# Inverse-square-distance attention: V made through a transpose, norm squares on VectorE, and the second root over two units

### Which function is being tuned?

```python
x = x + attn(layernorm(x), W_in, b_in, W_out, b_out)     # x: 4 x 4096 x 1024
x = x + layernorm(x) @ sign(W_ffn).T

def attn(X, W_in, b_in, W_out, b_out):                   # 16 heads, Q, K, V, G of 64 each
    Q, K, V, G = split(X @ W_in + b_in)
    dist = sqrt(max(|Q|^2 + |K|^2 - 2 Q K^T, 0))
    W = (EPS + dist) ** -2
    W = W / (EPS + sum(W, axis=-1))
    return (G * (W @ V)) @ W_out + b_out
```

### What was edited?

The weights are split in two tiles (K and Q; V and gate), each loaded as soon as its last reader is done. V is projected like the other groups, by 512-column matmuls into a transposed layout; VectorE evicts it with the bias to `vt`, TensorE turns it by four transposes, and VectorE places it in `Vs`. V and gate groups use both PSUM banks in turn. The squares for the norms move from GpSimd to VectorE, which multiplies `st` with a copy of `st` that TensorE has put in PSUM by a matmul with the identity. In the prologue ScalarE evicts the groups in VectorE's place. The second root works on two units (2048 columns) at once, so ScalarE's order is first, first, third of two. The weighted sum stands eight units behind, the squaring four steps behind in GpSimd's program, and the spliced work starts at unit 3 of a pair and is spread to unit 127.

```diff
-LAG = 7
-SQD = 2
-B0 = 12
+LAG = 8
+SQD = 4
+B0 = 3
...
+    Wkq = at("Wkq", [128, NCH * 256], BF16, o_w)
+    Wvg = at("Wvg", [128, NCH * 256], BF16, o_w + 4096)
...
-                sync.wait_ge(s_ppf, GPP if q == 0 else GPP * q + 12)
                 if q >= 1:
+                    sync.wait_ge(s_ppf, GPP * (q - 1) + 12)
                     sync.wait_ge(s_S, UPP * (q - 1) + 64 * (hp + 1))
                 else:
+                    sync.wait_ge(s_e0, GPP)
                     sync.wait_ge(s_ms, 6)
...
+            w = Wkq if kind in "KQ" else Wvg
+            j0 = c * 256 + (0 if kind in "KV" else 128)
+            return tensor.matmul(dst, w[:, j0:j0 + 128], XnT[:, c * SLEN + n * 512:c * SLEN + (n + 1) * 512],
                                  start=(c == 0), stop=(c == NCH - 1))
 
-        def project_v(t, dst):
-            k = t % 4
-            for c in range(NCH):
-                i = tensor.matmul(dst[:, k * 128:(k + 1) * 128],
-                                  XnT[:, c * SLEN + t * 128:c * SLEN + (t + 1) * 128],
-                                  Wp[:, c * 512 + 384:c * 512 + 512],
-                                  start=(c == 0), stop=(c == NCH - 1))
-            return i
-
-        def rowsum(dst, q, m, row):
-            tensor.wait_ge(s_ksq, m + 1 if q == 0 else 12 + 6 * (q - 1) + m // 2 + 1)
+        def turn_v(dst):
+            for k in range(4):
+                i = tensor.transpose(dst.bitcast(BF16)[:, k * 128:(k + 1) * 128],
+                                     vt[:, k * 128:(k + 1) * 128], ident[:])
+            i.then_inc(s_vt, 1)
...
         def splice(q, j):
+            g0 = GPP * (q - 1)
             if 0 <= j < 48:
                 gi, quarter = j // 4, j % 4
                 kind, n = group_of(gi)
                 if quarter == 0:
                     if gi == 0:
-                        tensor.wait_ge(s_w, 16 * (q + 1))
+                        tensor.wait_ge(s_wkq, 16 * (q + 1))
                         tensor.wait_ge(s_hl, 2 * q)
-                    tensor.wait_ge(s_ppf, GPP * q + max(0, gi - 1))
+                    if q >= 2 or gi >= 2:
+                        tensor.wait_ge(s_ppf, g0 + max(0, gi - 1))
+                    else:
+                        tensor.wait_ge(s_v0, 8)
                 for c in range(2 * quarter, 2 * quarter + 2):
                     i = project(kind, n, ppb[gi % 2], c)
                 if quarter == 3:
                     i.then_inc(s_pp, 1)
-            if 48 <= j < 84 and j % 6 < 2:
-                m = 2 * ((j - 48) // 6) + j % 6
+            if 49 <= j < 73 and j % 2 == 1:
+                m = (j - 49) // 2
                 if m == 0:
-                    tensor.wait_ge(s_ppf, GPP * q + 11)
-                rowsum(ppb[0], q, m, m)
-            if 49 <= j < 109:
-                gi, quarter = 12 + (j - 49) // 5, (j - 49) % 5
+                    tensor.wait_ge(s_ppf, g0 + 12)
+                else:
+                    tensor.wait_ge(s_ksq, 12 * q + m)
+                tensor.matmul(ppb[1], ident[:], st[:, m * 512:(m + 1) * 512],
+                              start=True, stop=True).then_inc(s_kc, 1)
+            if 52 <= j < 76 and j % 2 == 0:
+                m = (j - 52) // 2
+                tensor.wait_ge(s_ksq, 12 * q + m + 1)
+                rowsum(ppb[0], m, m)
+            if 76 <= j < 124:
+                gi, quarter = 12 + (j - 76) // 4, j % 4
                 kind, n = group_of(gi)
+                bank = ppb[(gi + 1) % 2]
                 if quarter == 0:
-                    tensor.wait_ge(s_ppf, GPP * q + gi)
-                if quarter < 4:
-                    if kind == "V":
-                        i = project_v(4 * n + quarter, ppb[1])
+                    if gi == 12:
+                        tensor.wait_ge(s_wvg, 16 * (q + 1))
+                        tensor.wait_ge(s_ksq, 12 * q + 12)
+                    elif gi == 13:
+                        tensor.wait_ge(s_hl, 2 * q + 2)
+                    elif gi < 22:
+                        tensor.wait_ge(s_v, 8 * (q - 1) + gi - 13)
                     else:
-                        for c in range(2 * quarter, 2 * quarter + 2):
-                            i = project(kind, n, ppb[1], c)
-                    if quarter == 3:
-                        i.then_inc(s_pp, 1)
+                        tensor.wait_ge(s_ppf, g0 + gi - 1)
+                for c in range(2 * quarter, 2 * quarter + 2):
+                    i = project(kind, n, bank, c)
+                if quarter == 3:
+                    i.then_inc(s_pp, 1)
+            if 81 <= j <= 109 and (j - 81) % 4 == 0:
+                n = (j - 81) // 4
+                tensor.wait_ge(s_ppf, g0 + 13 + n)
+                turn_v(ppb[(n + 1) % 2])
...
+        def place_v(q, n, src):
+            vector.wait_ge(s_vt, 8 * q + n + 1)
+            vector.tensor_copy(
+                out=Vs[q % 2][:, n * 768:(n + 1) * 768].rearrange("p (t k e) -> p t k e", k=3, e=64)[:, :, 0:3:2, :],
+                in_=src.bitcast(BF16)[:, 0:512].rearrange("p (t k e) -> p t k e", k=2, e=64)).then_inc(s_v, 1)
+
+        def k_square(q, m):
+            vector.wait_ge(s_kc, 12 * (q - 1) + m + 1)
+            if m == 0:
+                vector.wait_ge(s_kq[0], 96 * q)
+                vector.wait_ge(s_kq[1], 96 * q)
+            elif m >= 2:
+                vector.wait_ge(s_ksum, 12 * q + m - 1)
+            vector.tensor_tensor(out=sq[:, (m % 2) * 512:(m % 2) * 512 + 512], in0=ppb[1],
+                                 in1=st[:, m * 512:(m + 1) * 512], op=ALU.mult).then_inc(s_ksq, 1)
...
             if 4 <= j <= 48 and j % 4 == 0:
                 gi = j // 4 - 1
-                kind, n = group_of(gi)
                 if gi == 0:
                     vector.wait_ge(s_kq[0], 96 * q)
                     vector.wait_ge(s_kq[1], 96 * q)
-                evac(q, GPP * q + gi, kind, n, ppb[gi % 2])
-            if 53 <= j <= 108 and (j - 53) % 5 == 0:
-                gi = 12 + (j - 53) // 5
-                kind, n = group_of(gi)
-                if gi == 12:
-                    vector.wait_ge(s_bv, 16 * (q + 1))
+                evac(q, gi, ppb[gi % 2])
+            if 50 <= j < 74 and j % 2 == 0:
+                k_square(q, (j - 50) // 2)
+            if j == 75:
+                hi_lo(q, ppb[0])
+            if 80 <= j <= 124 and j % 4 == 0:
+                gi = 12 + (j - 80) // 4
+                if 12 < gi < 20:
+                    vector.wait_ge(s_vt, 8 * q + gi - 12)
+                evac(q, gi, ppb[(gi + 1) % 2])
+            if 82 <= j <= 110 and (j - 82) % 4 == 0:
+                n = (j - 82) // 4
+                if n == 0:
                     vector.wait_ge(s_av, UPP * (q - 1))
-                evac(q, GPP * q + gi, kind, n, ppb[1])
-            if j == 85:
-                hi_lo(q, ppb[0])
+                place_v(q, n, ppb[(n + 1) % 2])
...
+        def evac(g):
+            kind, n = g
+            k = PRO_IDX[g]
+            src = ppb[k % 2]
+            scalar.wait_ge(s_pp, k + 1)
+            if kind == "K":
+                scalar.activation(out=st[:, n * 512:(n + 1) * 512], in_=src, func=AF.Identity,
+                                  bias=bias[:, 0:1]).then_inc(s_e0, 1)
...
-        def third(u):
-            scalar.wait_ge(s_p2, u + 1)
-            o = (u % (2 * YB)) * 1024
-            scalar.activation(out=yr[:, o:o + 1024], in_=yr[:, o:o + 1024], func=AF.Abs_reciprocal_sqrt,
+        def third(b):
+            scalar.wait_ge(s_p2, 2 * b + 2)
+            o = (b % YB) * 2048
+            scalar.activation(out=yr[:, o:o + 2048], in_=yr[:, o:o + 2048], func=AF.Abs_reciprocal_sqrt,
                               bias=EPS * EPS, scale=2.0 * EPS).then_inc(s_p3, 1)
...
-            if 1 <= u <= NU:
-                third(u - 1)
+            if u % 2 == 1 and 3 <= u <= NU + 1:
+                third(u // 2 - 1)
...
-        def k_square(q, i):
-            c0 = i * 1024
-            gpsimd.wait_ge(s_ppf, GPP * q + 2 * i + 2)
-            if i == 0:
-                gpsimd.wait_ge(s_kq[0], 96 * q)
-                gpsimd.wait_ge(s_kq[1], 96 * q)
-            else:
-                gpsimd.wait_ge(s_ksum, 12 * q + 2 * i)
-            gpsimd.tensor_tensor(out=sq[:], in0=st[:, c0:c0 + 1024], in1=st[:, c0:c0 + 1024],
-                                 op=ALU.mult).then_inc(s_ksq, 1)
+        gpsimd.wait_ge(s_e0, GPP)
+        gpsimd.dma_start(out=Wkq[:], in_=wkq_h[1]).then_inc(s_wkq, 16)
+        gpsimd.dma_start(out=Wvg[:], in_=wvg_h[1]).then_inc(s_wvg, 16)
 
         def square(u):
-            gpsimd.wait_ge(s_p3, u + 1)
+            gpsimd.wait_ge(s_p3, u // 2 + 1)
...
-                if 44 <= j < 80 and (j - 44) % 6 == 0:
-                    k_square(q, (j - 44) // 6)
-                if j == 112:
-                    gpsimd.wait_ge(s_ppf, GPP * (q + 1))
-                    if q + 1 < NPAIR:
-                        gpsimd.dma_start(out=Wp[:], in_=win_h[q + 1]).then_inc(s_w, 16)
-                    else:
```

(136 more changed lines are left out.)

56 lines of the change are left out of this document (11 added, 45 removed).

### What did one profiled run look like?

The page is one execution under the profiler, slowest core; times in us unless marked ns, Lnnn a source line. Parts: engine busy times, 40 slices in busy tenths (PEclk is TensorE's granted clock), DMA queues, the critical chain, the costliest instruction groups (busy, mean ns, idle before and its releaser), DMA issues.

```text
span 2417.9 us, 30842 instructions; the slowest of 8 cores (2408.8 to 2417.9 us)
## 1 busy us (share of the span) xinstructions
PE 1941.5 (80%) x8256; PEld 707.0 (29%) x8256; DVE 1675.0 (69%) x1670; ACT 2035.9 (84%) x2217; POOL 2041.4 (84%) x1107
## 2 busy tenths in 40 slices
PE   5857778778787778778787778887787778999898
PEld 3412332223222332223222332223222332222244
DVE  8857666776677666776677666766677566666565
ACT  2379889998899889998899889988899889999711
POOL 0169988999799988999899989999899988999840
PEclk9979986998779986998779986999779886555699
DMA  6420001000010001000010001000010004100211
GB/s 170 129 46 1 14 1 33 1 14 1 1 32 1 14 1 32 1 14 1 1 32 1 14 1 32 1 14 1 5 28 1 14 1 138 42 1 1 83 66 79
DMA packets 16166, 64.34 MB, mean 27 GB/s; under 512 B 2944, under 2 KB 4352, under 8 KB 13696
## 3 DMA queue, kind: packets, MB, share of 16 engines
q1 hardware_dynamic: 14704, 51.88, 7.4%
q0 software_dynamic: 1296, 10.49, 2.7%
HBM read 51.48 MB, written 8.39 MB: 25 GB/s over the span
## 4 chain that ended last, share of the span: by engine, by line
ACT 36%; issue 29%; PE 25%; DVE 8%; DMA 1%; ACTq 1%; POOL 1%; SPq 0%; DVEq 0%; POOLq 0%
ACT yr L591 19%; ACT yr L597 16%; PE pS L314 6%; PE pA L365 5%; PE pp L263 4%; PE pp L271 2%; PE pS L387 2%; PE pp L256 2%; PE pp L412 2%; DVE yr L491 2%; DVE Vs L449 2%; DVE bns L476 1%; DVE Hp L445 1%; ACT sE L607 1%; POOL wr L661 1%
## 5 line engine op out<-in xcount | busy, mean ns | idle before, releaser
L661 POOL TENSOR_TENSOR wr<-yr 128x1024 bf16<-128x1024 f32 x1024 | 1908.9, 1892 | 169.4 <-ACT yr L597 165.9
L491 DVE SCALAR_TENSOR_TENSOR yr<-yr,pS 128x1024 f32<-128x1024 f32 x1024 | 1250.2, 1221 | 662.8 <-ACT yr L591 655.7
L591 ACT ACTIVATE yr<-pS 128x1024 f32<-128x1024 f32 x1024 | 1062.9, 1038 | 189.6 <-PE pS L314 186.7
L597 ACT ACTIVATE yr<-yr 128x1024 f32<-128x1024 f32 x1024 | 1100.4, 1075 | 1.0 <-DVE yr L491 1.0
L314 PE MATMUL pS<-Qh,Kh 68*128 68x512 bf16 x2048 | 756.0, 457 | 288.7 <-DVE yr L491 267.3
L365 PE MATMUL pA<-wr,Vs 128*128 128x512 bf16 x2048 | 764.8, 462 | 1.8 <-POOL wr L661 1.8
L314 PEld LDWEIGHTS pS<-Qh,Kh 68*128 68x128 bf16 x2048 | 161.8, 103 | 828.1 <-issue 785.7
L256 PE MATMUL pp<-XnT,Wp 128*128 128x512 bf16 x1024 | 332.2, 417 | 54.7 <-DVE Hp L445 39.8
L365 PEld LDWEIGHTS pA<-wr,Vs 128*128 128x128 bf16 x2048 | 223.5, 115 | 310.6 <-issue 201.2
L263 PE MATMUL pp<-Wp,XnT 128*128 128x128 bf16 x2048 | 169.5, 233 | 78.8 <-DVE Vs L449 73.2
L263 PEld LDWEIGHTS pp<-Wp,XnT 128*128 128x128 bf16 x2048 | 140.5, 104 | 194.2 <-issue 169.4
(11 more groups left out here) (42 smaller groups left out, 602.7 us busy)
## 6 DMA issues: line engine op xcount, KB each, us to landing
xst<-x SPq DMA_DIRECT2D x32, 512.0 KB, 3.7
Wp<-w_in POOLq DMA_DIRECT2D x8, 1024.0 KB, 11.3
Kh<-st SPq DMA_DIRECT2D x16, 512.0 KB
xt<-x SPq DMA_DIRECT2D x16, 512.0 KB, 12.9
y<-xt SPq DMA_DIRECT2D x16, 512.0 KB, 2.6
Qh<-st SPq DMA_DIRECT2D x16, 256.0 KB
wffn<-w_ffn SPq DMA_DIRECT2D x1, 4096.0 KB, 21.2
woutb<-w_out POOLq DMA_DIRECT2D x1, 2048.0 KB, 17.3
```

The costliest lines, as they stand in the source:

```text
L491: vector.scalar_tensor_tensor(out=yr[:, o:o + 1024], in0=yr[:, o:o + 1024], scalar=0.5 / EPS, in1=pS[u % 2][:], op0=ALU.add, op1=ALU.mult) ...
L591: scalar.activation(out=yr[:, o:o + 1024], in_=pS[u % 2][:], func=AF.Abs_reciprocal_sqrt).then_inc(s_p1, 1)
L597: scalar.activation(out=yr[:, o:o + 1024], in_=yr[:, o:o + 1024], func=AF.Abs_reciprocal_sqrt, bias=EPS * EPS, scale=2.0 * EPS).then_inc(s ...
L661: gpsimd.tensor_tensor(out=wr[u % (2 * YB)][:], in0=yr[:, o:o + 1024], in1=yr[:, o:o + 1024], op=ALU.mult).then_inc(s_sq, 1)
```

### How fast was the old version?

| | before |
|---|---|
| time, median of 3 runs | 2417.33 us (2411.72 to 2469.3) |
| profiled execution: its own time | 2419.52 us |
| its span, slowest core | 2417.9 us (cores 2408.8 to 2417.9) |
| GpSimd (POOL) busy | 2041.4 us, 84% |
| ScalarE (ACT) busy | 2035.9 us, 84% |
| TensorE (PE) busy | 1941.5 us, 80% |
| VectorE (DVE) busy | 1675.0 us, 69% |
| mean granted TensorE clock of that core | 0.829 |

### What was predicted before the run?

GpSimd's squaring, 1.864 us per unit, was taken as the floor, with ScalarE's two roots nearly as long. The terms summed as 2417 - 58 - 10 + 15 = 2364 us; predicted 2365 us, range 2295 to 2435.

### Did it help?

New time over old: 1.0061, so slower.

The changed kernel takes 2432.97 us (median of 6 runs, 2428.61 to 2476.24) against 2417.61 us for the kernel before. The ratio is 1.0061, with a 95% interval of 1.0042 to 1.0079: 0.6% slower, where 2% faster had been forecast. In the uppermost runs of both kernels a die ran at a lower clock; the ratio leaves them out.

A forecast was written before the change was run, and what follows sets the result against it.

The forecast's parts named there:

- seven pairs with spliced work: Score loop, all pairs but the last: 251 us each instead of about 259, saving 56 to 60 us in all.
- the prologue: Before the loop: VectorE loses 24 evictions, saving some 10 us.
- the last pair: Pair with nothing spliced in: root order costs about 0.12 us per unit at the low clock, 15 us.
- The V and gate stretch: Where V and gate groups are spliced in: 50 units per pair at 1.93 us, 97 us, against 2.29 before.
- The norm stretch: 24 units per pair at 2.2 us, 53 us: each second unit TensorE waits for VectorE's square.
- the root saves ScalarE little: Second root of 2048 columns on ScalarE: little saved, and GpSimd would hide it; no size given.
- 259 us for one of its pairs: Kernel before, per pair: about 64 units at 1.85 us and 64 at 2.2.
- the 54 units forecast at 1.87: Units of each pair outside the two slower-forecast groups: 1.87 us each, 101 us per pair.
- The strongest way to the other side: Every stretch: paired roots and TensorE's waits add 0.1 to 0.2 us per unit, low clock, near 2480 us; slower by over 2%: 0.18.
- the floor of the squaring: GpSimd in the score loop: squaring one unit takes 1.864 us, and this bound stays after the change.

### Why was the prediction wrong?

The main cause is where TensorE's new steps stand. The change put its norm copies and V transposes one unit behind the VectorE step that they wait for, and each such wait makes the next scores late. With these steps and the row sums moved one unit later, and nothing else, the changed kernel took 2319.0 us for 2433.0. The second cause is the root over two units: with the root back on one unit the changed kernel took 2385.7 us, and put alone on the kernel before it made that slower, 2516.8 us for 2418.9. With both put right 2265.2 us were measured, 154 us below the kernel before; as the change stood, it ended 15 us above.

The forecast was 2417 us, less 58 for seven pairs with spliced work, less 10 for the prologue, plus 15 for the last pair. In the profiled runs the seven pairs cost 8 us instead, which is 66 us of the 68 us between 2365 and 2433; the other two terms were 3 and 2 us off.

**The V and gate stretch was forecast at 1.93 us per unit and took 2.21. This is the step that failed: the wait of the new transposes was put at nothing.** I saw that the second PSUM bank takes away the old wait (TensorE's V matmuls waited 73.2 us for VectorE to empty the bank in the kernel before, and do not now), and did not see that the new transposes bring another. VectorE evicts V to `vt` right behind its combination of one unit; TensorE's transposes stand in its next unit, ahead of the weighted sum and the scores of the unit after. So TensorE waits for the eviction, and the scores come late. The timeline of the changed kernel shows one of the eight in a pair (L524 is the combination, L471 the eviction, L268 the transposes, L394 the weighted sum, L321 the scores, L661 the first root):

```profile
1425.27 2.35 DVE L524 SCALAR_TENSOR_TENSOR yr<-yr,pS 128x1024 f32<-128x1024 f32 x2 [1.16 <-ACT yr L661]
...
1427.54 0.74 DVE L471 TENSOR_SCALAR vt<-pp,bias 128x512 bf16<-128x512 f32 x1
1427.76 1.03 ACT L661 ACTIVATE yr<-pS 128x1024 f32<-128x1024 f32 x1
...
1428.44 0.58 PE L268 MATMUL pp<-ident,vt 128*128 128x128 bf16 x4 [0.77 <-DVE vt L471]
...
1428.82 1.06 PE L394 MATMUL pA<-wr,Vs 128*128 128x512 bf16 x2
1428.82 0.59 ACT L677 ACTIVATE sE<-pA 64x512 f32<-64x512 f32 x1
...
1429.67 1.06 PE L321 MATMUL pS<-Qh,Kh 68*128 68x512 bf16 x2
...
1430.88 1.03 ACT L661 ACTIVATE yr<-pS 128x1024 f32<-128x1024 f32 x1 [1.47 <-PE pS L321]
```

The PSUM buffer was free when VectorE's two combinations ended, at 1425.27 + 2.35 = 1427.62. The scores for it started 2.05 us later, at 1429.67, behind the transposes and the weighted sum (here at the lower of TensorE's two clock levels, which lengthens both: the granted clock was 0.57 from 1428 to 1432 us and 1.00 in the 3 us before), and ScalarE idled 1.47 us. With the transposes alone moved one unit on, the kernel took 2366.6 us for 2433.0 and the stretch 2.01 us per unit. My 50 units at 0.28 us too little make 14 us per pair, 98 us in seven pairs. That run accounts for 66 of them. Of the rest, about 10 us (0.03 x 48 x 7) go with the root over two units: with all steps later the stretch takes 2.00 us per unit, and 1.97 with the root on one unit too. Lower than that it came in no kernel here, so 1.93 was also too low a level.

**The norm stretch was forecast at 2.2 us per unit for 24 units, with this very wait named.** The mechanism was right and the term about 3 us per pair too small: from the starts of the combinations these 24 units (52 to 76 of a pair) took 2.34 us each, and units 48 to 80, which hold them, 2.22. Nor was it a fixed price: with copies, row sums and transposes all one unit later units 48 to 80 fell to 2.00. I priced the wait at the norm copy and did not ask whether the transposes, two blocks further down in the same function, had the same form.

**The root over two units was charged only in the last pair.** There the forecast had 15 us, and 13 were measured (257 us for 244), by the mechanism given: ScalarE does first, first, double second, and wants the odd unit's scores about 0.9 us after the even one's, while at the low clock TensorE has four 512-column matmuls to put ahead. From the changed kernel's timeline in that pair:

```profile
2123.44 1.90 ACT L667 ACTIVATE yr<-yr 128x2048 f32<-128x2048 f32 x1
2123.69 1.01 PE L321 MATMUL pS<-Qh,Kh 68*128 68x512 bf16 x2 [0.47 <-DVE yr L524]
2124.49 1.06 PE L394 MATMUL pA<-wr,Vs 128*128 128x512 bf16 x2
2125.24 1.01 ACT L661 ACTIVATE yr<-pS 128x1024 f32<-128x1024 f32 x1
2125.35 1.06 PE L321 MATMUL pS<-Qh,Kh 68*128 68x512 bf16 x2
...
2126.56 1.02 ACT L661 ACTIVATE yr<-pS 128x1024 f32<-128x1024 f32 x1 [0.30 <-PE pS L321]
2127.48 1.90 ACT L667 ACTIVATE yr<-yr 128x2048 f32<-128x2048 f32 x1
```

The odd unit's scores start at 2125.35 and ScalarE waits 0.30 us for them; two units take 4.04 us. With the root on one unit (the kernel that keeps the rest of the change) the first root waits for no scores in this pair, and in these lines two units take 3.70 us:

```profile
2117.73 1.09 ACT L667 ACTIVATE yr<-yr 128x1024 f32<-128x1024 f32 x1
2118.68 1.06 ACT L661 ACTIVATE yr<-pS 128x1024 f32<-128x1024 f32 x1
2119.58 1.10 ACT L667 ACTIVATE yr<-yr 128x1024 f32<-128x1024 f32 x1
2120.53 1.07 ACT L661 ACTIVATE yr<-pS 128x1024 f32<-128x1024 f32 x1
2121.43 1.11 ACT L667 ACTIVATE yr<-yr 128x1024 f32<-128x1024 f32 x1
2122.38 1.07 ACT L661 ACTIVATE yr<-pS 128x1024 f32<-128x1024 f32 x1
```

The Trainium skill (TensorE: Matmul & The Clock Gate, Part 1) gives 426.7 ns from start to start for 512 columns at the low level of 1.2 GHz. The trace agrees: from 2124.49 to 2125.35 two such matmuls take 0.86 us, at a granted clock of 0.61 from 2110 to 2132 us. What I missed is the cost in the pairs with spliced work. It is 4.6 us in each of the seven (271.6 us for 267.0), in the first 16 units (2.08 us per unit for 2.00) and the V and gate stretch (2.21 for 2.13) and not in the units between. On the kernel before it is 9.4 us (279.8 for 270.4), in all stretches. The longer distances that came with it show no part in this: with them kept and only the root put back, the changed kernel took 2390.8 us, for 2385.7 with the distances put back too. That the root saves ScalarE little was right: where the odd unit's scores were in time, two units took 3.65 us for 3.70.

**The kernel before was read too low as well, and that hid part of the miss.** I took 259 us for one of its pairs, and the trace has 270.4: units 16 to 48 pass at 1.91 us rather than the 1.85 of one window, and 80 units, not 64, pass slowly, at 2.23. For the changed kernel I took 251 us and 271.6 were measured. The two errors, 11 and 21 us per pair, partly cancel in the saving. That is luck: with the kernel before read right, the same forecast for the changed one would have given about 2286 us, 147 us off instead of 68. Of the 21 us some 14 lie in the V and gate stretch, 3 in the norm stretch and 5 in the 54 units forecast at 1.87, which took 1.93 in units 16 to 48 and 2.08 in the first 16. The kernel before takes 1.91 and 1.93 there. Of the 0.15 us that are new in the first 16 units about half go with the root over two units: 2.00 without it, and 2.07 for 1.93 where it alone was put on the kernel before. The rest goes with the other changes, among them the spliced work that now starts at unit 3; no run takes these apart.

**The prologue came out as forecast.** 10 us were forecast from moving evictions to ScalarE, and the loop starts 13 us sooner on the slowest core, 6 to 13 us by core; no run tests what of the new prologue does it. **The clock did not fall.** The mean granted clock rose from 0.829 to 0.890, and the kernel was still 0.6% slower; what the higher clock gave by itself no run shows.

The strongest way to the other side had been named as the two roots in a row together with TensorE's in-order waits, adding 0.1 to 0.2 us per unit in every stretch and ending near 2480 us by way of a low clock. Both mechanisms are there, but not in every stretch: against the kernel before, the first 16 units pass 0.15 us slower and the last pair 0.10, units 16 to 48 and 48 to 80 only 0.02 and 0.07, and units 80 to 128 pass 0.08 faster. The low clock did not come.

### What carries over to other kernels?

Where an in-order engine serves a tight loop and spliced work of several stages, ask of every wait in the splice how many loop units back the awaited step stands. One unit back, it stood here right behind the step that frees the loop's own buffer, and the wait delayed the next unit; two units back, it was over by then: the norm copies waited 91.6 us for VectorE and the transposes 55.8 us, and with these steps one unit later neither waited for it at all. Moving them took 114 us off the changed kernel, twice the 58 us that the seven pairs had been forecast to save.

A larger instruction can bring no more than the time that it saves its engine, here 0.05 us of ScalarE's time per two units. When it makes the engine want its inputs in bursts, price it in every stretch by the slack of the second input, not just by the cost saved.

### What did the runs show that I had not expected?

- One ScalarE activation of 2048 columns takes 1908 ns for two of 1075 ns, but two units gain just 0.05 us of ScalarE's time, since one activation starts before the one ahead of it has ended: two second roots of 1024 columns took 0.95 us each from start to start, one of 2048 takes 1.79 us, and the first roots give half of that back, at 0.93 us each for 0.90. In these lines of the changed kernel's timeline two units take 2105.07 - 2101.42 = 3.65 us, for 3.70 with the root on one unit:

```profile
2101.42 1.96 ACT L661 ACTIVATE yr<-pS 128x1024 f32<-128x1024 f32 x2
...
2103.28 1.90 ACT L667 ACTIVATE yr<-yr 128x2048 f32<-128x2048 f32 x1
...
2105.07 1.01 ACT L661 ACTIVATE yr<-pS 128x1024 f32<-128x1024 f32 x1
```

  The Trainium skill (VectorE: DVE Perf Modes, on the TRN2 errata) puts a ScalarE operation from SBUF to SBUF at 224 cycles plus the columns at 1.2 GHz, from which I estimate 1040 and 1893 ns. The durations agree (medians of 1064 ns in the kernel before and 1902 ns in the changed one); the saving that one would estimate from the fixed term, 187 ns per two units, is not there: the two units gain 50 ns.
- The V placement, a bf16 copy out of PSUM, takes VectorE 0.42 us where the f32 eviction of the same 512 columns takes 0.74 us. This line is from the changed kernel's timeline:

```profile
1433.14 0.42 DVE L476 COPY Vs<-pp 128x512 bf16<-128x512 bf16 x1
```

- The root over two units costs about twice as much on the kernel before (80 us by the profiled spans, 98 by the medians) as on the changed one (44 to 47 us). So how much a burst costs depends on the kernel around it; that the waits for the single PSUM bank make the difference is my guess and not shown.
- With all later steps and the root on one unit, GpSimd still waits 87.9 us for the second root, and a pair runs at 250.0 / 128 = 1.95 us per unit for GpSimd's 1.864: the floor of the squaring is not reached.
